# Tile results ahead of weight work, six gather buffers, and low halves of token rows from TensorE

## The edit

- The row ring grows from four buffers to six (`ROWS_RING`; the two new ones are the second normalisation's buffers of batches 0 and 1), each row batch gets a buffer and a bank of its own, and the initial gathers are six, of which five stand behind the first three `unscales`. In the loop the scatter of tile j is followed by `unscales(j + 3)`, `slot_weights(j + 2)` and the gather of tile j + 6.
- `result(c - 1)` moves ahead of `low` and `lows` in VectorE's tile.
- The weight units are spread: from tile 2 on one high and one low per tile, up to tile 12; squares at the tile's end. POOL now waits for a semaphore `powers_ok` that each power scale raises.
- The row turn becomes an fp32 product with a scaled identity (`row_ident`). TensorE forms the rest of a row in the same bank, the scaled row again less the high half (`rows_rest`, with `minus16`), and ScalarE copies it out as the low half. VectorE's `row_low` goes.
- `low(2, 1)` moves from the second normalisation to between the two selections; the tile list `tile_ei` is written ahead of the destination list.

```diff
+ROWS_RING = 6
-ALL_PREPARED = 11
+ALL_PREPARED = 14
...
-        xs = [... for r in range(2)] + [x[:, ...] for r in range(2)]
+        xs = [... for r in range(2)] + [x[:, ...] for r in range(2)] + [buf[:] for buf in xn2[0:2]]
...
         def rows_of(b):
-            return rows1[:, b % 2 * TB * D:(b % 2 + 1) * TB * D]
+            return (rows1[:] if b < 2 else kvp)[:, b % 2 * TB * D:(b % 2 + 1) * TB * D]
+        def rows_bank(b):
+            return bank[3 + b]
...
-        TILE_HIGH = {1: [(4, 0)], 3: [(4, 2)], 4: [(5, 0)], 6: [(5, 2)], 7: [(6, 0)], 9: [(6, 2)], 10: [(7, 0)], 11: [(7, 2)]}
+        TILE_HIGH = {2: (4, 1), 3: (4, 2), 4: (5, 0), 5: (5, 1), 6: (5, 2), 7: (6, 0), 8: (6, 1), 9: (6, 2), 10: (7, 0), 11: (7, 1),
+                     12: (7, 2)}
+        TILE_SQUARES = {0: [(4, 0), (4, 1)], 1: [(4, 2)], 2: [(5, 0), (5, 1)], 3: [(5, 2)], 4: [(6, 0)], 5: [(6, 1)], 6: [(6, 2)],
+                        7: [(7, 0)], 8: [(7, 1)], 9: [(7, 2)]}
+        TILE_LOW = {**TILE_HIGH, 0: (3, 1), 1: (3, 2)}
...
             def turn_rows(b):
                 pe.wait_ge(s["h2T_ok"], DC * (b + 1))
-                        mm = pe.transpose(bank[3 + b % 2][:, at:at + P], h_chunk(dc, b, t), keep[:, C_ID:C_ID + P])
+                        mm = pe.matmul(rows_bank(b)[:, at:at + P], h_chunk(dc, b, t), row_ident[:], start=True, stop=True)
                 mm.then_inc(s["rows_done"], 1)
+
+            def rows_rest(b):
+                if b == 0:
+                    pe.wait_ge(s["minus_ok"], 1)
+                pe.wait_ge(s["row_hi_ok"], b + 1)
+                halves = v3(rows_of(b).bitcast(F16), TB)
+                for t in range(TB):
+                    for dc in range(DC):
+                        at = t * D + dc * P
+                        pe.matmul(rows_bank(b)[:, at:at + P], h_chunk(dc, b, t), row_ident[:], start=(t == 0 and dc == 0), stop=False)
+                for t in range(TB):
+                    mm = pe.matmul(rows_bank(b)[:, t * D:(t + 1) * D], minus16[:], halves[:, t, 0:D], start=False, stop=(t == TB - 1))
+                mm.then_inc(s["rest_done"], 1)
...
             turn_rows(3)
+            rows_rest(0)
...
+            rows_rest(1)
+            rows_rest(2)
+            rows_rest(3)
             norm(2, W2_OF)
...
             row_high(2)
+            row_high(3)
+            row_low(0)
+            row_low(1)
+            row_low(2)
+            row_low(3)
             high(3, 0)
-            row_high(3)
             high(3, 1)
...
             def tile_step(c):
                 mult_pieces(c)
-                for prep in at_tile(TILE_NORM, c):
-                    power_scale(*prep)
-                for unit in at_tile(TILE_LOW, c):
-                    low(*unit)
+                if c in TILE_NORM:
+                    power_scale(*TILE_NORM[c])
+                if c and not last(c):
+                    result(c - 1, (c - 1) % 2)
+                if c in TILE_LOW:
+                    low(*TILE_LOW[c])
                 lows(c)
...
-            for j in range(4):
-                gather(j)
+            gather(0)
             po.wait_ge(s["tile_ok"], 1)
             chosen = [unscales(j) for j in range(3)]
+            for j in range(1, ROWS_RING):
+                gather(j)
...
-                if j + 4 < SLOT_TILES:
-                    gather(j + 4)
                 if j + 3 < SLOT_TILES:
-                    slot_weights(j + 3, unscales(j + 3))
+                    chosen.append(unscales(j + 3))
+                if j + 2 < SLOT_TILES:
+                    slot_weights(j + 2, chosen[j + 2])
+                if j + ROWS_RING < SLOT_TILES:
+                    gather(j + ROWS_RING)
```

More of the change, by code:

```diff
@@ L345, in layer @@
         staged_in = [sem(f"staged_in{r}") for r in range(STAGED)]
-        xs_in = [sem(f"xs_in{r}") for r in range(4)]
-        rows_out = [sem(f"rows_out{r}") for r in range(2)]
+        xs_in = [sem(f"xs_in{r}") for r in range(ROWS_RING)]
+        rows_out = [sem(f"rows_out{b}") for b in range(B)]
         y_out = [sem(f"y_out{r}") for r in range(2)]
@@ L802, in tile_step @@
                     read_expert(c + 1)
-                for prep in at_tile(TILE_NORM, c):
-                    norm(*prep)
+                if c in TILE_NORM:
+                    norm(*TILE_NORM[c])
                 if c == 0:
@@ L948, in _ @@
             modulated2(1)
+            scaled_identity()
             high(1, 2)
@@ L977, in tile_step @@
                     slots_out(c + 1)
[L978 to L981, removed]
+                if c in TILE_HIGH:
+                    high(*TILE_HIGH[c])
                 if c >= 2:
@@ L986, in tile_step @@
                     sc.activation(act_hi[c % 2][:, cols], act[:, cols], ACT.Copy).then_inc(s["act_hi_ok"], 1)
-                for unit in at_tile(TILE_HIGH_END, c):
-                    high(*unit)
-                for unit in at_tile(TILE_SQUARES_END, c):
+                if c == 1:
+                    high(4, 0)
+                for unit in TILE_SQUARES.get(c, []):
                     squares(*unit)
@@ L1209, in _ @@
             second_normed(2)
-            low(2, 1)
             updated(3)
@@ L1247, in _ @@
                 link(ve.tensor_tensor(this[:, SUM0:SUM0 + ne], prev[:, SUM0:SUM0 + ne], prev[:, SUM0 - d * E:SUM0 - d * E + ne], ALU.add))
-            row_low(1)
-            row_low(2)
+            low(2, 1)
             ve.wait_ge(s["r_done"], B)
@@ L1369, in tile_step @@
                     slot_weights()
-                for unit in at_tile(TILE_LOW_END, c):
-                    low(*unit)
-                if c:
+                    low(2, 2)
+                if c == 1:
+                    low(4, 0)
+                if last(c):
                     result(c - 1, (c - 1) % 2)
@@ L1472, in _ @@
             last_row = po.to_reg(TOKENS + P - 1)
-            for r in range(2):
-                po.wait_ge(rows_out[r], 16 * B // 2)
+            for b in range(B):
+                po.wait_ge(rows_out[b], 16)
             po.wait_ge(s["gates_out"], 16)
@@ L1478, in _ @@
             po.wait_ge(s["source_ok"], 1)
-            for j in range(4):
-                gather(j)
+            gather(0)
             po.wait_ge(s["tile_ok"], 1)
             chosen = [unscales(j) for j in range(3)]
+            for j in range(1, ROWS_RING):
+                gather(j)
             po.wait_ge(s["dest_ok"], 1)
             po.wait_ge(s["weights_ok"], 1)
-            for j in range(3):
+            for j in range(2):
                 slot_weights(j, chosen[j])
```

86 lines of the change are left out of this document (42 added, 44 removed).

## The program it belongs to

```python
h = _layernorm(x) * (1 + ca) + sa                 # x: (4, 256, 256)
x = x + ga * attn(h, W_in, b_in, W_out, b_out)    # A = sum(K/|K| * V); Y = (A * Q) W_out^T + b_out + h
h = _layernorm(x) * (1 + cb) + sb
x = x + gb * ffn(h)

def ffn(xt):                                      # E = 8, H = 256, F = 704
    probs = softmax(xt @ router_w.T)
    topk_w, topk_idx = top_k(probs, 2)            # weights normalised to sum 1
    for e in range(E):
        gate = silu(xt @ Wg[e].T); up = xt @ Wu[e].T
        out = out + gate * up @ Wd[e].T * comb[:, e:e+1]
```

## Where the time went without the edit

| | us |
|---|---|
| median of 3 runs | 273.75 |
| lowest and highest of them | 269.12, 274.25 |
| the profiled execution | 272.6 |
| its span | 270.4 |
| TensorE busy (2380 products) | 223.1 (83%) |
| VectorE busy | 179.3 (66%) |
| ScalarE busy | 158.5 (59%) |
| POOL busy | 113.9 (42%) |

### One profiled run, no edit

How to read it: one execution, slowest core, us unless ns; L and a number is a source line. 1 busy time by engine, 2 the same in 40 slices (tenths; PEclk the granted TensorE clock), 3 DMA queues, 4 the chain that set the end, 5 groups by cost and what they waited for, 6 DMA issues and landing times.

```text
span 270.4 us, 6531 instructions
## 1 busy us (share of the span) xinstructions
PE 223.1 (83%) x2380; PEld 186.2 (69%) x2380; DVE 179.3 (66%) x464; ACT 158.5 (59%) x281; POOL 113.9 (42%) x150
## 2 busy tenths in 40 slices
PE   8698999986971699973998599598888999999950
PEld 3425658666761269962897399597878999999940
DVE  1457669998598997992568277767974556645540
ACT  2304899994687178673588459688733554444420
POOL 1226838685010360164226431814556454455322
PEclk9779999997775569998699599999999999999996
DMA  7996336728323074586146533533334343333231
GB/s 232 370 409 273 80 102 216 247 83 285 130 69 116 12 269 146 187 247 187 28 141 176 167 108 72 167 57 62 58 62 69 62 78 79 71 61 61 24 37 19
DMA packets 15202, 35.96 MB, mean 133 GB/s; under 512 B 1920, under 2 KB 9472, under 8 KB 15172
## 3 DMA queue, kind: packets, MB, share of 16 engines
q1 hardware_dynamic: 8416, 24.00, 26.1%
q0 software_dynamic: 5152, 9.05, 17.4%
q10 hardware_dynamic: 1604, 2.51, 2.8%
HBM read 30.42 MB, written 6.17 MB: 135 GB/s over the span
## 4 chain that ended last, share of the span: by engine, by line
PE 28%; issue 26%; DMA 18%; DVE 15%; ACT 4%; POOL 4%; POOLq 2%; ACTq 1%; DVEq 0%
PE bank L759 14%; DMA out<-shared,dest_i 13%; PE bank L787 7%; PE bank L541 3%; DMA small<-in_small 3%; DVE W L1044 2%; PE bank L630 1%; PE bank L507 1%; POOL rows L1456 1%; DMA x<-token_rows,source_i 1%; PE bank L552 1%; ACT W L833 1%; DVE W L1127 1%; ACT W L846 1%; PE bank L726 1%
## 5 line engine op out<-in xcount | busy, mean ns | idle before, releaser
L759 PE MATMUL bank<-x,W 128*128 128x128 f16 x1518 | 89.7, 220 | 1.5 <-DVE shared L1337 1.0
L759 PEld LDWEIGHTS bank<-x,W 128*128 x1518 | 87.9, 99 | 3.0 <-ACT x L968 1.8
L1492 POOL DMA_INDIRECT out<-shared,dest_i x23 | 36.5, 1587 | 82.0 <-DVE shared L1358 75.4
L974 ACT ACTIVATE x<-bank,unscale 128x256 f32<-128x256 f32 x69 | 30.9, 471 | 46.0 <-PE bank L759 40.2
L1337 DVE SCALAR_TENSOR_TENSOR shared<-bank,unscale,x 128x256 f32<-128x256 f32 (+1 forms) x92 | 36.5, 415 | 29.6 <-ACT x L974 28.4
L1044 DVE SCALAR_TENSOR_TENSOR W<-staged,w_scale_bits,W 128x1408 f16<-128x1408 f32 (+1 forms) x24 | 41.6, 1734 | 1.2 <-ACT W L840 0.7
L840 ACT ACTIVATE W<-staged,w_scale_bits 128x1408 f16<-128x1408 f32 (+1 forms) x24 | 36.0, 1499 | 7.6 <-DVE w_scale_bits L1025 4.9
L833 ACT ACTIVATE W<-staged 128x1408 bf16<-128x1408 f32 (+1 forms) x24 | 33.8, 1409 | 1.1 <-DMA staged<-in_w 1.1
L787 PE MATMUL bank<-W,shared 128*128 x204 | 26.0, 284 | 1.1 <-issue 0.7
L787 PE MATMUL bank<-W,xn 128*128 x187 | 24.0, 285 | 1.3 <-DVE W L1044 1.2
L787 PEld LDWEIGHTS bank<-W,shared 128*128 128x128 f16 x204 | 19.9, 101 | 4.9 <-issue 1.2
(11 more groups left out here) (178 smaller groups left out, 314.7 us busy)
## 6 DMA issues: line engine op xcount, KB each, us to landing
staged<-in_w SPq DMA_DIRECT2D x16, 704.0 KB, 5.9
staged<-in_w SPq DMA_DIRECT2D x8, 768.0 KB, 4.2
x<-in_x SPq DMA_DIRECT2D x4, 256.0 KB, 9.3
W<-in_wmod SPq DMA_DIRECT2D x2, 512.0 KB, 9.0
token_rows<-mod_rows ACTq DMA_DIRECT2D x1, 1024.0 KB
out<-x SPq DMA_DIRECT2D x4, 256.0 KB, 3.4
token_rows<-rows SPq DMA_DIRECT2D x4, 256.0 KB, 2.3
W<-in_w_in ACTq DMA_DIRECT2D x1, 896.0 KB, 7.7
```

What stands on the lines that cost most here:

```text
L759: mm = pe.matmul(bank[2 + n][:, col:col + P], neurons(e, part, kc, of), half[:, kc * P:(kc + 1) * P], start=(k == 0), stop=(k == len(terms ...
L974: sc.activation(sig[:, n * PIECE:(n + 1) * PIECE], bank[2 + n][:, 0:PIECE], ACT.Silu, scale=unscale[c % 4][:, 0:1]).then_inc(s["sig_ok"], 1)
L1492: po.indirect_dma_start(out, bass.IndirectOffsetOnAxis(dest_i[:, j:j + 1], 0), y_sb[r], None, bounds_check=last_row, oob_is_err=True, comp ...
```

## Expected

In the expert loop 25.2 us were not TensorE's work, with gathers hanging on scatters of late results. Gains of 22.5 in the loop and 0.5 ahead of it, off the 273.75 median, left 250.8: forecast 250 us, range 246 to 258.

## Timing with the edit

The edit saved 9.2% of the run time.

The changed kernel takes 248.39 us (median of 10 runs, 244.63 to 250.52), the kernel before 272.33 (10 runs beside them, 269.12 to 274.62): a ratio of 0.908, 95% interval 0.900 to 0.916. The forecast was 250 us, with a range of 246 to 258. The profiled execution took 244.82 us, with a span of 242.8.

A forecast was written before the change was run, and what follows sets the result against it.

The forecast's parts named there:

- The term of the loop: Expert loop, first product of tile 0 to that of the last tile: 131.7 against 154.2 us, 22.5 gained.
- then SiLU and products, end the first products at 5.1: Tile 0: after TensorE's 3.85 us, SiLU and VectorE's products end 5.1 us from the tile's start.
- The term ahead of the loop: Row and selection work before tile 0: 0.5 us gained, with ends of 1.2 gained and 4.5 lost.
- tile 0, expected at 97 to 99: Sign at the loop's start: tile 0 at 97 to 99 us; wrong if behind 102.
- Four tiles of lead: Loop gathers: each hangs on the scatter six tiles before, 24 us of lead against 7.3; gather waits go to nothing.
- tile sums of 5.5 and 5.3: Loop, work per tile: VectorE 5.5 us at most, ScalarE 5.3, both within 5.9, so TensorE sets the pace.
- VectorE's wait for the product of the tile before: VectorE's early result in the loop: waits up to 1 us, costed at nothing, with 1.7 us of cover.
- The scatter's landing: Loop scatters: 5.26 us, under 5.9. Rival: at 6.3 it sets the pace, 8 us back, 258; chance 0.08.
- Rows at half clock: Rival ahead of the loop: low halves stay at 2.4 us each, tile 0 4.5 late, 255; chance 0.12.
- the Trainium skill: Row turn: by its rule on transposes four turns lose 1.7 us; ahead of the loop 1.2 lost, 251.3.
- Late gathers: Rival in the loop: six gathers at once land late or the edit fails; 12 us of waits stay, 262; chance 0.05.
- the result's wait: Rival in VectorE's loop tile: waiting for the down product stretches every interval; at 7.2 us, 276; chance 0.03.

The follow-up runs named there:

- the rows undone: Changed kernel with rows as before: turn by transposes, low halves by VectorE, `low(2, 1)` ahead of the last update; loop as changed. 250.54 us.
- the version with both cures: Changed kernel with gathers 4 and 5 behind the first two slot weights and, in the last tile, an earlier down product and result. 246.07 us.
- the unread rests: Changed kernel with rows as before, plus TensorE issuing the products of four rests into banks that nobody reads. 248.39 us.

## Afterwards

### Why the prediction was right, and where it was not

**The sum held, its two terms did not.** 22.5 and 0.5 were forecast. In the profiled execution they are 20.7 and 7.0, and of the 7.0 only 2.6 can be put down to the change, as the next lines show. So 1.8 too much in the loop and 2.1 too little ahead of it cancel. That the time came within 2 us of 250 is in this part luck.

**The term of the loop** failed in its first tiles: tile 4 was put 24.5 us behind tile 0 and came 26.3 behind (25.6 to 26.6 in the five profiles with this loop). From there 107.2 us were forecast and 107.2 measured. The step that missed is "then SiLU and products, end the first products at 5.1": they ended at 7.1, because the second SiLU piece came late. With two of the five gathers put off, the two sums come out (24.3 and 131.5 against 24.5 and 131.7). I had priced the six early gathers for what they free and not for what they hold up in tile 0. On what ScalarE waited is not shown: the products of that piece had ended.

**The term ahead of the loop** missed by more. Its price went by VectorE's chain and by what the rests cost, with 1.2 as the most that could be gained. It weighed the clock of the rests alone; left out were the clock behind the first gather, where nothing was put down, and the half-clock stretches ahead of the last update, which do not keep their place. So tile 0, expected at 97 to 99, came at 91.8 to 95.8 in the profiles with the changed rows. Three executions have a half-clock stretch at the same place ahead of the last update, so they can be compared: before, the rows undone, and the version with both cures, whose code ahead of the first gather is that of the changed kernel. The windows 64:72 and 80:92 of each, in this order:

```profile
64.00:72.00 8.00, 8.00 (x37) 7.34 (x37) 4.22 (x10) 4.92 (x8) 0.70 (x2) 0.57 0.60 203
80.00:92.00 12.00, 3.64 (x28) 2.20 (x29) 10.56 (x36) 5.77 (x6) 0.00 (x0) 0.57 0.20 66
```

```profile
64.00:72.00 8.00, 8.00 (x37) 7.29 (x37) 4.22 (x10) 5.21 (x9) 0.70 (x1) 0.57 0.58 205
80.00:92.00 12.00, 4.01 (x27) 2.16 (x28) 11.14 (x40) 4.64 (x5) 0.72 (x1) 0.57 0.20 68
```

```profile
64.00:72.00 8.00, 8.00 (x37) 7.32 (x37) 2.63 (x9) 5.07 (x9) 0.70 (x1) 0.57 0.29 107
80.00:92.00 12.00, 8.36 (x62) 5.35 (x62) 10.87 (x46) 8.18 (x11) 1.67 (x3) 0.86 0.55 176
```

Their last updates start at 72.52, 72.36 and 71.91, their first gathers at 92.27, 91.28 and 89.98, and tile 0 at 98.86, 97.95 and 95.67. So tile 0 is 3.2 us earlier than before, 0.6 of it ahead of the last update. That part is not the change's: the first update, at 38 us and ahead of the row turns, is already 0.5 apart, and over the profiles with the changed rows it moves by 1.3. At like clocks 2.6 are gained. From the last update to the first gather it is 1.7 (19.75 less 18.07), a little over the 1.2. Behind the first gather it is 0.9 more: the products that nobody reads stand between it and the slot transposes, and they run at half clock before the change and at full clock after it. That the rests bring this about was shown only in part (0.6, with the unread rests). With the rows undone, and then in the version with both cures (gather, those products, transposes):

```profile
91.28 1.30 POOL L1486 DMA_INDIRECT rows<-token_rows,source_i  x1 [16.25 <-DVE tile_ei L1317]
...
93.73 2.29 PE L646 MATMUL bank<-W,ident 128*128 128x512 f16 x5
95.82 0.63 PE L742 MATMUL bank<-ident,rows 128*128 128x128 f16 x4
```

```profile
89.98 1.30 POOL L1483 DMA_INDIRECT rows<-token_rows,source_i  x1 [15.40 <-DVE tile_ei L1314]
...
92.23 1.24 PE L646 MATMUL bank<-W,ident 128*128 128x512 f16 x5
93.71 0.40 PE L746 MATMUL bank<-ident,rows 128*128 128x128 f16 x4 [0.24 <-DMA rows<-token_rows,source_i]
```

The other 4.4 us of the 7.0 stand ahead of the last update, which starts at 68.11 in the profile after the change; there the half-clock stretches fell elsewhere (last section).

**The causes in the loop.** "Four tiles of lead" was right, and the ring alone gives it. The early result, which the prediction named beside it, adds 1 to 2 us by the loops then (134.8 against 132.7 to 133.7) and nothing by the medians. The spreading of the weights, on which the prediction rested its tile sums of 5.5 and 5.3, is worth 5.0 by the loops, beside six buffers. That VectorE's wait for the product of the tile before is harmless held: where there is one, it is 0.2 to 1.1 us. The scatter's landing, priced at 5.26, did not stay inside a tile: the scatters of tiles 2 to 7 each wait for the one before, and stand 8.2, 4.7, 7.3, 5.7, 5.2 and 5.3 us behind it. What was wrong is that this would set the pace from 6.3 on: the lead of six buffers took up the two long ones, and no interval from tile 4 on is over 6.11.

**The rivals.** Rows at half clock did not come in the changed kernel, but did with the turn by transposes, where the first gather came 1.1 us late (19.2 from the last update to it) and not 4.5; the same 19.2 came once with the rests at full clock, so the 1.1 are those of the last store. By the Trainium skill (Perfetto Trace Analysis, section Transposes) a logical transpose should not be a standard matmul. The trace agrees on the operation (0.63 for four transposes above, 1.06 for a turn by products after the change), but in this kernel the runs show no gain from it: 247.90 against 248.39. Late gathers and the result's wait did not come.

### What to carry to other kernels

A ring of buffers is a lead in time: compute the circle from the use of a buffer to its next rows, and compare it with the ring's length times the pace. Once it is shorter, a delay inside it costs little (here 1 to 2 us at most for the later result); while it is longer, each delay adds to waits that return, so undoing one part at a time understates them. A delay outside the circle, as two weight units in one tile here, is paid with the longer ring too. Transfers issued early have a price at the place where they are issued: put ahead only those that are wanted soon. And to price a small edit, compare stretches of traces that start alike rather than medians of four runs.

### What had not been expected of the hardware

Where TensorE's half clock falls changes from execution to execution of the same code. The code of the changed kernel up to the first gather ran in eight of these profiles, and the stretches lie in three places: four have them in 42:46 and 56:60 (mean clock 0.57 to 0.59), with tile 0 at 91.8 to 92.9, three in 64:72 (0.79), with tile 0 at 94.6 to 94.7, and one in 64:72 (0.57), with tile 0 at 95.7. Two of them: after the change, with the clock at 0.59 and 0.57 in the windows 42:46 and 56:60 and 1.00 in 64:72, and with the late result, with 1.00 in the first two and 0.79 in the third. After the change:

```profile
42.00:46.00 4.00, 4.00 (x17) 3.37 (x16) 3.92 (x12) 3.97 (x9) 3.77 (x6) 0.59 0.58 164
56.00:60.00 4.00, 4.00 (x14) 3.33 (x14) 3.50 (x6) 3.28 (x7) 3.84 (x4) 0.57 0.51 139
64.00:72.00 8.00, 7.50 (x60) 7.06 (x60) 6.85 (x31) 7.40 (x14) 1.39 (x2) 1.00 0.41 131
```

With the late result:

```profile
42.00:46.00 4.00, 4.00 (x28) 3.74 (x28) 3.93 (x11) 3.97 (x9) 3.77 (x6) 1.00 0.60 222
56.00:60.00 4.00, 4.00 (x22) 3.59 (x22) 3.93 (x8) 4.00 (x9) 3.19 (x5) 1.00 0.25 34
64.00:72.00 8.00, 8.00 (x52) 7.73 (x52) 4.23 (x11) 5.71 (x11) 0.79 (x2) 0.79 0.39 129
```

TensorE was busy for all of 42:46 and 56:60 in both. Tile 0 started at 91.83 and at 94.72, 2.9 us apart, where all ten runs of the changed kernel lie within 5.9. What places these stretches was not settled.
